# A state-space layer's B rows by a replicating DMA instead of TensorE, the drive in PSUM, and loops written out

**Profiler page.** One profiled execution on the slowest core, in us unless ns is written; L12 is line 12 of the kernel. 1 busy time (PEld: TensorE's weight loads), 2 busy tenths in 40 slices (PEclk: granted clock), 3 DMA queues, 4 the chain that ended last, 5 costly groups with the idle time before them and its releaser, 6 DMA issues. The chain is left out here.

```text
span 3129.1 us, 38985 instructions
## 1 busy us (share of the span) xinstructions
PE 2880.8 (92%) x9873; PEld 1729.2 (55%) x9873; DVE 2807.3 (90%) x3645; ACT 1916.5 (61%) x3467; POOL 807.7 (26%) x372
## 2 busy tenths in 40 slices
PE   8999999999999999999999999999999999999742
PEld 6787777778778785444444444443444444444421
DVE  8889889888888883189999999999999999999998
ACT  6899889889889894244444454444445444444542
POOL 3200000000000001024444444344434434444444
PEclk9999999999999999999999999999999999999965
DMA  8999999999999998776666766666666666666400
GB/s 313 339 363 364 346 347 360 346 352 355 345 355 357 339 349 305 277 256 225 232 230 235 249 223 223 225 236 224 238 243 222 224 225 235 225 234 230 125 7 7
DMA packets 207531, 828.06 MB, mean 265 GB/s; under 512 B 19186, under 2 KB 79556, under 8 KB 206852
## 3 DMA queue, kind: packets, MB, share of 16 engines
q1 hardware_dynamic: 206804, 826.10, 73.9%
q0 software_dynamic: 560, 0.35, 0.1%
HBM read 816.14 MB, written 10.24 MB: 264 GB/s over the span
## 5 line engine op out<-in xcount | busy, mean ns | idle before, releaser
L1092 PE MATMUL acc<-adjb,node_h 128*128 128x512 f32 (+1 forms) x3120 | 1380.2, 590 | 0.1
L855 DVE TENSOR_TENSOR adj_lo<-adjb,adj_hi 128x512 fp32r<-128x512 f32 (+1 forms) x1560 | 964.4, 682 | 155.8 <-ACT adj_hi L592 154.3
L507 POOL TENSOR_TENSOR ysum<-ysum,weighted 128x1024 f32<-128x1024 f32 (+1 forms) x320 | 741.9, 2318 | 1159.1 <-DVE hist L920 1148.0
L1092 PEld LDWEIGHTS acc<-adjb,node_h 128*128 128x128 f32 x3120 | 600.1, 193 | 653.9 <-issue 626.2
L592 ACT ACTIVATE adj_hi<-adjb 128x512 fp32r<-128x512 f32 (+1 forms) x1560 | 872.8, 613 | 104.7 <-PE acc L1084 39.9
L920 DVE TENSOR_TENSOR_SCAN hist<-decay,state,drive 128x512 f32<-128x512 f32 (+1 forms) x640 | 788.6, 1271 | 12.0 <-issue 10.6
L1082 PE MATMUL acc<-adj_hi,item_lo 128*128 128x512 f32 (+1 forms) x1560 | 619.9, 397 | 34.9 <-DVE adj_lo L855 31.5
L650 ACT ACTIVATE decay<-dt,Aneg_c 128x512 f32<-128x512 f32 (+1 forms) x640 | 419.8, 703 | 337.1 <-DVE hist L920 333.4
L1084 PE MATMUL acc<-adj_hi,item_hi 128*128 128x512 f32 (+1 forms) x1560 | 605.5, 388 | 0.0
L1083 PE MATMUL acc<-adj_lo,item_hi 128*128 128x512 f32 (+1 forms) x1560 | 605.4, 388 | 0.0
L935 DVE TENSOR_TENSOR weighted<-hist,c_all 128x1024 f32<-128x1024 f32 (+1 forms) x320 | 378.7, 1184 | 5.7 <-PE c_all L1147 5.6
(11 more groups left out here) (125 smaller groups left out, 1683.6 us busy)
## 6 DMA issues: line engine op xcount, KB each, us to landing
adjb<-in_adj_main SPq DMA_DIRECT2D x988, 768.0 KB, 5.6
adjb<-in_adj_last SPq DMA_DIRECT2D x52, 408.0 KB, 4.2
x_in<-in_x SPq DMA_DIRECT2D x19, 256.0 KB, 7.7
x_dram<-x_s SPq DMA_DIRECT2D x19, 256.0 KB, 5.8
x_in<-x_dram SPq DMA_DIRECT2D x19, 256.0 KB, 4.5
out_rows<-x_in SPq DMA_DIRECT2D x19, 256.0 KB, 5.2
node_h<-in_featT SPq DMA_DIRECT2D x3, 1280.0 KB, 7.2
adjr<-in_adj_rest SPq DMA_DIRECT2D x38, 32.0 KB, 4.5
```

The lines of the kernel that those rows point to most:

```text
L507: nc.gpsimd.tensor_tensor(y, y, weighted[m % 2][:, :, 0:w], ALU.add).then_inc(summed, 1)
L855: nc.vector.tensor_tensor(adj_lo[:, t % SPLIT, 0:w], adjb[:, slot, j, 0:w], adj_hi[:, t % SPLIT, 0:w].bitcast(F32), ALU.subtract).then_inc ...
L1092: ins = nc.tensor.matmul(acc[par][:, 0:w], node_h[:, cols], adjb[:, slot, j, 0:w], start=(t == 0), stop=False)
```

**Starting point.**

- time, median of 3 runs (lowest, highest): 3133.57 us (3131.43, 3133.7)
- the profiled execution: its time, its span: 3130.95 us, 3129.1 us
- busy over the span: PE, DVE, ACT, POOL: 92%, 90%, 61%, 26%
- stretch 0 to 1280 us (layer 0): PE, DVE, ACT, POOL busy: 1234.79, 1036.89, 1073.70, 65.85 us
- stretch 1360 to 2900 us (layer 1): PE, DVE, ACT, POOL busy: 1457.14, 1524.24, 723.23, 640.14 us
- DMA share and rate, layer 0, layer 1: 0.93 at 345 GB/s, 0.67 at 230 GB/s
- granted TensorE clock, layer 0, layer 1: 0.99, 0.99 of full speed

**Reference program.**

```python
h = relu(layernorm(x));  x = x + relu(adj @ (item_feat @ W_item.T + b_item) + h @ W_user.T + b_user)   # layer 0
h = relu(layernorm(x))
h = relu(adj @ h @ gcn_w + gcn_b); h = layernorm(h) * ln_g + ln_b                                     # layer 1
xc, z = split(h @ w_in)              # 256 channels each
u = silu(causal_conv4(xc) + conv_b)
dbc = u @ w_xp                       # 8 + 16 + 16 columns
dt = softplus(dbc[:, :8] @ w_dt + b_dt);  B = dbc[:, 8:24];  C = dbc[:, 24:]
dA = exp(dt[:, :, None] * A)         # 256 channels x 16 states
dBu = dt[:, :, None] * B[:, None, :] * u[:, :, None]
# over the nodes:  hst = dA_t * hst + dBu_t ;  y_t = hst @ C_t
x = x + ((ys + u * D_skip) * silu(z)) @ w_out
```

**Change tried.**

- B no longer goes over TensorE. ScalarE copies B's rows out of PSUM (`b_rows`), stores them in a scratch in HBM (`b_dram`), and every second step issues a DMA that reads two rows and writes them to all 128 partitions, into a ring of three slots in SBUF (`b_rep`). C still goes over TensorE.
- The drive is one buffer in PSUM, in the two banks that B's spreads had, where it was two buffers in SBUF. Each drive waits for the scan just before it.
- GpSimd's sum waits for the weighing alone, not for the next scan too.
- All hardware loops are written out as straight code, on every engine; waits with register values become waits on constants.

```diff
-        pick = place("layer1", "pick", [P, 2 * NS, P], BF16)
+        pick = place("layer1", "pick", [P, NS, P], BF16)
+        b_rep = place("layer1", "b_rep", [P, BSLOTS, 2, CW])
...
-        drive = [pair(f"drive{k}") for k in range(2)]
...
-        b_all = [bank(f"b_all{i}") for i in range(2)]
+        drive = ctx.enter_context(nc.psum_tensor("drive", [P, HALF, CW], F32))
...
-            for f in range(-1, 4):
+            for f in range(-1, NC + 2):
                 at(f)
 
-            with fori(0, (NC - 6) // 2) as i:
-                for k in range(2):
-                    one_round(Count(i, 2, 5 + k), Count(i, 2, 4 + k), Count(i, 2, 3 + k), Count(i, 2, 2 + k), k)
-            for f in range(NC - 2, NC + 2):
-                at(f)
...
-            def add_up(c, m, nxt, par):
+            def add_up(c, m, par):
...
-                pool.wait_ge(weighed, val(c * NS + (m + 1)))
-                if m + 1 < NS:
-                    pool.wait_ge(scanned, val(c * NS + (m + 2)))
-                elif nxt is not None:
-                    pool.wait_ge(scanned, val(nxt * NS + 1))
+                pool.wait_ge(weighed, c * NS + (m + 1))
...
+            def store_b(c):
+
+                act.wait_ge(front_act, act_at(c, "b_rows"))
+                if c >= 2:
+                    act.wait_ge(drive_ready, (c - 1) * NS)
+                w = width(c)
+                nc.scalar.dma_start(b_dram[c % 2, :, 0:w], rest_s[32:32 + NS, 0:w]).then_inc(b_stored, 16)
+
+            def load_b(c, m):
+
+                if c is None:
+                    return
+                k = (c * NS + m) // 2
+                act.wait_ge(b_stored, (c + 1) * 16)
+                if k >= BSLOTS:
+                    act.wait_ge(drive_ready, 2 * (k - BSLOTS + 1))
+                w = width(c)
+                nc.scalar.dma_start(b_rep[:, k % BSLOTS, :, 0:w],
+                                    b_dram[c % 2, None, m:m + 2, 0:w].broadcast_to([P, 2, w])
+                                    ).then_inc(b_in[k % BSLOTS], 16)
...
+                    if n % 2 == 1:
+                        load_b(*scan_index(s, f, n + 3))
...
+                        if f >= 1:
+                            act.wait_ge(b_stored, f * 16)
+                        nc.scalar.activation(rest_s[32:64, 0:w], misc[0][32:64, 0:w], ACT.Copy).then_inc(front_act, 1)
...
             def drives(c, m, par):
...
-                dve.wait_ge(b_spread, val(c * NS + (m + 1)))
+                k = (c * NS + m) // 2
+                dve.wait_ge(b_in[k % BSLOTS], (k // BSLOTS + 1) * 16)
...
-                if m >= 2 or known(c, 1):
-                    dve.wait_ge(scanned, val(c * NS + (m - 1)))
...
-                nc.vector.tensor_tensor(drive[m % 2][:, :, 0:w], dtu[par][:, :, 0:w],
-                                        b_all[m % 2][:, None, 0:w].broadcast_to([P, HALF, w]),
+                if m >= 1 or c >= 1:
+                    dve.wait_ge(scanned, c * NS + m)
+                w = width(c)
+                nc.vector.tensor_tensor(drive[:, :, 0:w], dtu[par][:, :, 0:w],
+                                        b_rep[:, k % BSLOTS, m % 2:m % 2 + 1, 0:w].broadcast_to([P, HALF, w]),
                                         ALU.mult).then_inc(drive_ready, 1)
...
                     nc.vector.tensor_tensor_scan(hist[m % 2][:, h, 0:w], decay[m % 2][:, h, 0:w],
-                                                       drive[m % 2][:, h, 0:w], state[:, m, h:h + 1],
+                                                       drive[:, h, 0:w], state[:, m, h:h + 1],
...
-                    c, m = scan_index(s, f, n + 2)
-                    if c is not None and not (n + 2 >= NS and f is None):
...
-                            pe.wait_ge(drive_ready, val(c * NS + (m - 1)))
-                        spread(c, m, b_all, 0, par if n + 2 >= NS else 1 - par, b_spread)
```

More of the change, by code:

```diff
@@ L26 @@
 STEPS = 16
+BSLOTS = 3
 NS = 16
@@ L40 @@
 FRONT_PE = ["gcn", "mean", "var", "xc0", "xc1", "z0", "z1", "dbc", "dt0", "dt1"]
[L43 to L63, removed]
 def act_at(c, name):
@@ L253, in gnn_mamba @@
         conv_tail = sem("conv_tail")
-        b_spread = sem("b_spread")
+        b_stored = sem("b_stored")
+        b_in = [sem(f"b_in{i}") for i in range(BSLOTS)]
         c_spread = sem("c_spread")
@@ L273, in width @@
         def width(c):
-            return LASTW if isinstance(c, int) and c == NC - 1 else CW
+            return LASTW if c == NC - 1 else CW
         def slot_of(g):
@@ L280, in gnn_mamba, with rounds, chunks0 @@
         TURNS = [(NG - 1) // RING] * RING + [1]
-        def rounds(fori, one_round):
+        def rounds(one_round):
             def at(f):
                 one_round(*[k if 0 <= k < NC else None for k in (f + 1, f, f - 1, f - 2)], f % 2)
-            for f in range(-1, 4):
+            for f in range(-1, NC + 2):
                 at(f)
-            with fori(0, (NC - 6) // 2) as i:
-                for k in range(2):
-                    one_round(Count(i, 2, 5 + k), Count(i, 2, 4 + k), Count(i, 2, 3 + k), Count(i, 2, 2 + k), k)
-            for f in range(NC - 2, NC + 2):
-                at(f)
-        def chunks0(fori, one_chunk):
-            for c in range(3):
-                one_chunk(c, c % 2)
[L301 to L306, removed]
+        def chunks0(one_chunk):
+            for c in range(NC):
+                one_chunk(c, c % 2)
+        item_banks = [drive[:, 0, :], drive[:, 1, :]] + c_all
         def items_at(g, all_so_far):
@@ L339, in load_x @@
                 settled(sp)
[L341 to L345, removed]
+                if c >= 2:
+                    sp.wait_ge(x1_ready, c - 1)
+                if c >= 1:
+                    sp.wait_ge(x_loaded, c * 16)
                 w = width(c)
                 if w == CW:
-                    sp.dma_start(x_in[par], x[bass.ds(val(c * CW), CW), :].rearrange("(r p) d -> p r d", p=P)
+                    sp.dma_start(x_in[par], x[c * CW:(c + 1) * CW, :].rearrange("(r p) d -> p r d", p=P)
                                  ).then_inc(x_loaded, 16)
@@ L362, in load_adj @@
                 last = NG if g == NG - 1 else g - RING + 1 if g >= RING else NG - 1 - RING + g + 1
-                if isinstance(back, int) and back < 0:
+                if back < 0:
                     if layer == 1:
@@ L379, in load_adj @@
                     w = width(c)
-                    sp.dma_start(adjr[:, par, 0:w], adj_rest[:, bass.ds(val(c * CW), w)]).then_inc(rest_in, 16)
+                    sp.dma_start(adjr[:, par, 0:w], adj_rest[:, c * CW:c * CW + w]).then_inc(rest_in, 16)
             def chunk0(c, par):
                 for g in range(NG):
-                    if not known(c, 1) and g in (1, 6, 13):
+                    if c < 1 and g in (1, 6, 13):
                         load_feat((0, 1, 6, 13).index(g))
                     load_adj(0, c, g, par)
-                    if g == 18 and known(c, 1):
+                    if g == 18 and c >= 1:
                         store_x1(c - 1)
@@ L450, in one_round @@
                         sp.wait_ge(x1_stored, (NC + 1) * 16)
-            rounds(sp.Fori, one_round)
+            rounds(one_round)
             sp.wait_ge(out_stored, (NC + 1) * 16)
@@ L521, in one_round @@
                     if n == 0:
-                        add_up(t, NS - 1, s, par)
+                        add_up(t, NS - 1, par)
                     else:
-                        add_up(s, n - 1, None, 1 - par)
-            rounds(pool.Fori, one_round)
+                        add_up(s, n - 1, 1 - par)
+            rounds(one_round)
         @block.scalar
@@ L548, in take_lnv @@
             def take_lnv(k, w, stat, count):
-                act.wait_ge(stat, val(count))
+                act.wait_ge(stat, count)
                 for rows, a, b in row_parts(w):
@@ L555, in take_rstd @@
             def take_rstd(k, w, lnv_done, count):
-                act.wait_ge(lnv_done, val(count))
+                act.wait_ge(lnv_done, count)
                 for rows, a, b in row_parts(w):
@@ L561, in normed @@
             def normed(k, w, src, shift_done, count, write):
-                act.wait_ge(shift_done, val(count))
+                act.wait_ge(shift_done, count)
                 for r, rows in row_tiles(w):
@@ L576, in node_rows @@
                 node = node_h[:, :].rearrange("p (t d) -> p t d", d=D)
[L577 to L581, removed]
+                normed(1, width(c), x1_s, x1_shift, c + 1,
+                       lambda r, rows: node[0:rows, c * 4 + r, :]).then_inc(node_ready, 1)
             def split_hi(c, g, w):
                 slot, turn = slot_of(g)
-                act.wait_ge(slot_in[slot], val((c * TURNS[slot] + turn + 1) * 16))
+                act.wait_ge(slot_in[slot], (c * TURNS[slot] + turn + 1) * 16)
                 for j in range(GT):
                     t = g * GT + j
-                    if t >= SPLIT or known(c, 1):
-                        act.wait_ge(tile_used, val(c * FULL + t - SPLIT + 1))
```

(125 more changed lines are left out.)

198 lines of the change are left out of this document (95 added, 103 removed).

**Effect.** The kernel now needs 4.8% more time.

The changed kernel takes 3284.37 us (median of 4 runs, 3281.8 to 3285.27), the kernel before 3133.64 us beside it (3131.43 to 3133.93). The ratio is 1.0481, with a 95% interval of 1.0464 to 1.0497: 151 us or 4.8% slower. That is above the forecast range.

A forecast was written before the change was run, and what follows sets the result against it. VectorE was taken to set the pace in layer 1, so relieving TensorE buys little by itself. Sum: 3133.6 - 36 (loops) + 38 (drive's wait) + 70 (GpSimd's sum) = about 3205 us, range 3110 to 3275 us.

The forecast's parts named there:

- the price of GpSimd's sum among VectorE's operations: Layer 1 rounds: GpSimd's sum, begun after the weighing, overlaps front operations with both operands in SBUF; +70 us.
- half the overlap: Front operations beside GpSimd's sum: half the overlap or more lost, some 5 us per round, 85 us over 20 rounds.
- The thought that the first comer passes undisturbed: GpSimd's sum against front operations: whichever engine comes first may pass undisturbed, so +70 us was taken instead of 85.
- seven steps of a round that the prediction counted: Steps where front operations with both operands in SBUF follow the weighing: about 10 us of overlap with GpSimd's sum.
- The plain steps: GpSimd's sum lies over the scan, which reads one operand from PSUM; 2.37 fits 2.45 us.
- The loops: Loop turns removed in both layers: 24 us in layer 0 plus 7 times 1.8 in layer 1, about -36 us.
- The drive's wait for the scan: VectorE's path: one drive buffer makes each drive wait for the scan just before; 0.12 us, 320 times, +38 us.
- B's path: Replicating DMA adds 512 KB each two steps, issued over 10 us ahead; nothing put on it.
- The prediction's way to a faster kernel: GpSimd and front operations hardly disturb each other, layer 0's loop turns cost 34 us: about 3115 us; chance of faster 0.24.
- the 0.7 us a round already lost: Loss per round already in the kernel before, subtracted from some 5 us per round of GpSimd's overlap with front operations.

**Why the prediction was wrong in size, though right in direction.**

Forecast were 3205 us, with a range up to 3275; measured were 3284.37. Direction and mechanism held: the price of GpSimd's sum among VectorE's operations was the largest positive term of the forecast. It was put at +70 us and measured at +156.

**The main cause.** GpSimd's sum now begins when the weighing ends, which puts it among VectorE's front operations with two operands in SBUF, and such an operation does not run while GpSimd's sum does. It waits for the sum's end. With the sum kept whole, but begun after those operations in four of a round's 16 steps, the changed kernel takes 3128.05 us: of its 3284.37 us, about 156 are this collision. The lengths of single operations add up to it. Per round `norm_lo` took 2.46 instead of 0.68 us, the six convolution operations 6.15 instead of 4.06, `dt` 3.37 instead of 1.22, `dtu` 3.25 instead of 1.22: 8.05 us. Fronts run beside scans in 19 rounds, which makes 153 us.

**The step that failed** was the size of this term. The prediction took half the overlap as lost, worked out 85 us and put in +70. It had read the half from one operation that met the last 0.28 us of a sum and grew by 0.15 us. The changed kernel shows what that operation was: the same wait, met at its end. `norm_lo` overlaps a sum by 1.90 us and grows by 1.78, `dtu` by 2.17 and grows by 2.03, `dt` by 2.28 and grows by 2.15. In all four cases the growth is the overlap less 0.12 to 0.14 us, whatever the overlap. So the cost is not a share of the overlap but all of it less a fixed 0.13 us, which halves a short overlap and hardly shows in a long one. What passes in the 0.13 us, no run shows. The Trainium skill has the rule in "SBUF — State Buffer", section "SBUF: two separate sides": the port pair that VectorE and GpSimd share is an exclusive lock held for the whole instruction, taken by whichever starts first, and a VectorE operation with two SBUF inputs needs it against a GpSimd operation that reads SBUF. The traces here agree, in both orders: `dt` blocked for about 2.1 us, and GpSimd's sum at 3.26 us instead of 2.35 behind `ta`.

The thought that the first comer passes undisturbed was right, and it was used the wrong way: it was a reason to take 15 us off. Of the seven steps of a round that the prediction counted, three have a single such operation after the weighing and cost VectorE nothing; the gate's multiply takes 1.22 us, less than the 1.36 of before. But in the other four another such operation follows the first, or the only one (`norm_lo`) starts after the sum, and that one meets nearly the full sum.

**The plain steps** were read rightly: the sum lies over the scan, and a scan with its drive in PSUM is not disturbed (2.44 us with the sum over it).

**The loops** were put at -36 us; written out alone they gave 37.1 (3132.1 to 3095.0). The split was off: 35 us came from layer 0, where 24 were forecast without a row that gives them, and about 2 from layer 1, where 12.6 were. In layer 1 the 1.8 us turns went away, but the round itself, from one gate multiply to the next, grew from 90.33 to 90.96 us. GpSimd's sum began 0.21 us after the drive's start instead of 0.16, reached further into the next scan, and that scan took 2.60 instead of 2.54 us. This is the same collision in small. The kernel before already had it in its own rounds outside the loop (90.97 us from 1453.60 to 1544.57 us), so the longer round goes with straight code; what delays GpSimd's start there stays open.

**The drive's wait for the scan** was put at +38 us. Added alone to the kernel before with its loops written out, it cost 24.4 (3095.03 to 3119.41 us): it moves the drive's start by 0.18 us, not the 0.12 forecast, but it also moves the next scan out of the sum's way (2.60 to 2.46 us).

**What is left**, and had nothing put in for it, is B's path, the drive in PSUM and the earlier sum in the plain steps, taken together: 3128.05 us with the sum begun later in four steps, against 3119.41 us for the kernel before with loops written out and the drive's wait, about 9 us. They were not run apart. B's DMA is not seen in it, as VectorE waited about 1 us for it in all. What is seen is that VectorE waited 10.4 us between 1500 and 2900 us for C's product on TensorE, a wait absent where B goes over TensorE. So taking B's 320 products off TensorE gained VectorE nothing that shows.

The measured steps, 3132.1 - 37.1 + 24.4 + 8.6 + 156.3, end at 3284.3 us because each is the difference of two measured kernels; the check from outside is the 153 us of the single operations. The wait put too high and the rest put at nothing came to 38 us forecast against 33 measured, so these two misses nearly cancelled by luck. The prediction's way to a faster kernel, about 3115 us with no collision and the loops' whole 34 us in layer 0, comes to 3125 us by its own terms (the loops 34 and 12.6 us, the wait 38), unless the 0.7 us a round already lost is counted back.

**What to carry to other kernels.**

Before GpSimd's work is moved in time, list VectorE's operations beside its new place by how many operands they read from SBUF, and count a whole GpSimd instruction for each place where one with two of them can come second. Do not read a rate from one short overlap: here 0.28 us cost 0.15 and 2.28 us cost 2.15. Find one pair that overlaps in full, or count full exclusion. Where such operations cannot be moved, let GpSimd wait for the last of them and begin under an operation that reads one operand from PSUM: here that alone turned 3284.37 into 3128.05 us. And time the parts of a bundled change apart: with only the loops written out, the kernel before took 3095.03 us, the lowest time of all the kernels measured here.

**What the runs showed of the hardware that was not expected.**

- A blocked VectorE instruction shows as a long one. In the changed kernel the engine is busy 1497 of 1540 us with 1268 instructions, before 1524 with 1403. Busy share said "same", the mean duration by line said where the time was.
- A turn of a loop did not cost the same in both layers. Written out, the eight turns of layer 0, where ScalarE, VectorE and TensorE hand each other tiles of 512 columns, gave 35 us, about 4.4 each; in layer 1 VectorE had stood 1.8 us at a turn, seven times. Why they differ was not tested. The Trainium skill, "Runtime: NRT & Kernel Launch", section "Instruction fetch mechanics", says that a taken branch whose target lies outside the two pages at hand stalls the engine until the target page is fetched; that the stalls before went with the loops agrees, but no run here shows the fetch itself.
- TensorE's granted clock in layer 1 fell from 0.99 of full speed to 0.92 in the changed kernel, and stood at 0.96 with the sum begun later. It falls behind gaps in which TensorE waits for the front. Three stretches of 5 us of the changed kernel, as start:end and length, then busy us and instruction count of PE, PEld, DVE, ACT and POOL, then granted clock, DMA share and GB/s:

```profile
2180.00:2185.00 5.00, 3.04 (x8) 1.05 (x6) 4.89 (x6) 1.95 (x5) 2.35 (x1) 1.00 0.50 177
2185.00:2190.00 5.00, 3.28 (x4) 1.40 (x5) 4.83 (x6) 2.55 (x6) 2.35 (x1) 0.54 0.23 61
2190.00:2195.00 5.00, 5.00 (x11) 2.25 (x10) 4.94 (x5) 4.91 (x8) 2.59 (x1) 0.78 0.73 212
```

  At 0.54 the engine is near the lower of its two levels, 1.2 of 2.4 GHz, right after a stretch in which it was busy 3 of 5 us. Part of the gaps comes from VectorE's stretched operations: between 1500 and 2900 us TensorE's wait for VectorE's `dt_pair` was 51.5 us in the changed kernel and 13.6 with the sum begun later. Another part goes with the rest of the change: TensorE's wait for `gh`, which ScalarE makes for the layer norm from VectorE's, was 73.6 and 86.1 us in these two, but 26.7 us with B over TensorE, loops written out and the drive's wait, and there the clock stood at 1.00. How much of the 9 us left over is the clock's was not measured apart.
